# A catch-up schedule for the context matmuls ahead of each block's output projection

**Trace summary.** One profiled execution on the slowest core, in us unless ns is written; L12 is line 12 of the kernel. 1 busy time (PEld: TensorE's weight loads), 2 busy tenths in 40 slices (PEclk: granted clock), 3 DMA queues, 4 the chain that ended last, 5 costly groups with the idle time before them and its releaser, 6 DMA issues.

```text
span 1237.7 us, 38896 instructions
## 1 busy us (share of the span) xinstructions
PE 1211.8 (98%) x15776; PEld 786.0 (64%) x15776; DVE 1180.5 (95%) x648; ACT 864.8 (70%) x1975; POOL 1144.8 (92%) x809
## 2 busy tenths in 40 slices
PE   6999999999999999999999999999999999999997
PEld 4367666666666666666666666666666666666665
DVE  8446999999999999999999999999999999999998
ACT  5535777777777677777777677777777777777773
POOL 5427999999999999999999999999999999999997
PEclk9999999999999999999999999999999999999999
DMA  2510001000110100000011100110011100000000
GB/s 79 124 45 28 29 28 36 36 27 28 36 68 35 38 36 32 25 33 36 34 51 44 47 30 25 36 36 31 23 52 60 37 29 36 36 29 25 36 28 19
DMA packets 32995, 47.73 MB, mean 39 GB/s; under 512 B 14384, under 2 KB 18608, under 8 KB 32944
## 3 DMA queue, kind: packets, MB, share of 16 engines
q1 hardware_dynamic: 32512, 46.60, 11.0%
q10 hardware_dynamic: 432, 0.40, 0.1%
HBM read 26.03 MB, written 4.19 MB: 24 GB/s over the span
## 4 chain that ended last, share of the span: by engine, by line
PE 93%; DVE 5%; ACT 2%; issue 1%; ACTq 0%; DVEq 0%
PE context_bank L1069 25%; PE scores L1011 22%; PE normalizers L1081 22%; PE scores L1041 17%; DVE mx L821 2%; PE scores L981 2%; PE context_bank L955 1%; PE scores L971 1%; DVE ex L829 1%; DVE ex L837 1%; PE scores L911 1%; ACT ex L644 0%; PE scores L976 0%; ACT ex L647 0%; PE context_bank L927 0%
## 5 line engine op out<-in xcount | busy, mean ns | idle before, releaser
L507 POOL TENSOR_TENSOR xnT<-ex 128x1024 f32<-128x1024 f32 x256 | 618.7, 2417 | 49.6 <-ACT ex L650 49.5
L821 DVE TENSOR_REDUCE mx<-scores 128x128 bf16<-128x2048 f32 x256 | 584.6, 2284 | 16.0 <-PE scores L1011 15.8
L829 DVE TENSOR_TENSOR ex<-ex,normalizers 128x2048 f32<-128x2048 f32 x250 | 569.2, 2277 | 2.7 <-ACT normalizers L613 2.5
L1069 PE MATMUL context_bank<-ex,v_st 128*32 128x128 f32 x8192 | 378.0, 281 | 4.4 <-DVE ex L837 3.9
L512 POOL TENSOR_TENSOR w_sb<-xnT 128x512 f32<-128x512 f32 x256 | 327.5, 1279 | 20.1
L1011 PE MATMUL scores<-q_st,k_st 72*128 72x128 bf16 x4096 | 326.3, 221 | 3.6 <-ACT ex L644 2.5
L1011 PEld LDWEIGHTS scores<-q_st,k_st 72*128 72x128 bf16 x4096 | 231.5, 98 | 115.0 <-issue 88.7
L1081 PE MATMUL normalizers<-w_sb,ident 128*128 128x128 f32 x2048 | 295.2, 287 | 1.4 <-POOL w_sb L512 0.7
L1069 PEld LDWEIGHTS context_bank<-ex,v_st 128*32 128x32 f32 x8192 | 178.3, 108 | 165.6 <-issue 108.4
L1081 PEld LDWEIGHTS normalizers<-w_sb,ident 128*128 128x128 f32 x2048 | 247.8, 191 | 56.2 <-issue 34.8
L1041 PE MATMUL scores<-mx,neg_ident 128*128 128x512 bf16 x1024 | 264.0, 380 | 1.6 <-DVE mx L821 1.6
(11 more groups left out here) (119 smaller groups left out, 296.5 us busy)
## 6 DMA issues: line engine op xcount, KB each, us to landing
k_st<-k_parts SPq DMA_DIRECT2D x64, 288.0 KB
v_st<-v_pad SPq DMA_DIRECT2D x64, 256.0 KB, 2.4
q_st<-q_parts SPq DMA_DIRECT2D x48, 96.0 KB
k_parts<-ex SPq DMA_DIRECT2D x12, 128.0 KB, 2.3
q_parts<-ex SPq DMA_DIRECT2D x12, 128.0 KB, 2.4
x_sb<-x SPq DMA_DIRECT2D x4, 256.0 KB, 5.1
out<-hid SPq DMA_DIRECT2D x3, 256.0 KB, 2.6
w_sb<-w SPq DMA_DIRECT2D x1, 640.0 KB, 3.7
```

What stands on the lines that cost most here:

```text
L507: pool.tensor_tensor(sum2[:, j % 2, :], e[:, 0:1024], e[:, 1024:2048], ALU.add).then_inc(s_pair, 1)
L821: dve.tensor_reduce(mx[:, par, :], all_heads(par), AX.X, ALU.max).then_inc(s_m, 1)
L829: dve.tensor_tensor(e, e, r, ALU.mult).then_inc(s_p, 1)
L1069: ins = pe.matmul(ps_c[32 * jj:32 * jj + 32, P * s:P * s + P], v_st[:, (k // QS) % 2, h, :], ex[:, k % EBUF, P * h:P * h + P], start=False ...
```

**Starting point.**

| what | value |
|---|---|
| median of 3 timed runs | 1241.6 us (1239.8 to 1241.73) |
| the profiled execution: its own time, its span | 1239.52 us, 1237.7 us |
| TensorE (PE) busy | 1211.8 us, 98% |
| VectorE (DVE) busy | 1180.5 us, 95% |
| GpSimd (POOL) busy | 1144.8 us, 92% |
| ScalarE (ACT) busy | 864.8 us, 70% |
| chain that ended last, by engine | PE 93%, DVE 5%, ACT 2% |
| VectorE's idle time ahead of the three output additions, all waiting on the projection | 3.3 us, longest 1.1 us |

**Reference program.**

```python
xn = _layernorm(x)
Q, K, V = proj(xn, Wq, bq), proj(xn, Wk, bk), proj(xn, Wv, bv)   # [1, 16 heads, 2048, 8]
scores = jnp.einsum('bhqd,bhkd->bhqk', Q, K) * scale
attn = jax.nn.softmax(scores, axis=1)                            # over the heads
context = jnp.einsum('bhqk,bhkd->bhqd', attn, V)
attention = jnp.einsum('bsd,ed->bse', context.transpose(0, 2, 1, 3).reshape(B, S, 128), Wo) + bo
return x + attention + ffn(xn)
```

**Patch.** In the first body of each block but the first, the contexts of the old block's last seven units are reordered. Steps 1 to 4 take five quarters each instead of four, the fifth one from the following unit; step 5 takes the four quarters of the last unit, and step 6 takes none. The copy, the projection and the output addition, which came in steps 6 and 7, now all come in step 6: the copy directly behind the large exponential, the projection behind the sum over heads, and the addition between VectorE's maximum and its multiplication. Step 7 opens the bank and takes its four quarters in two halves, on both sides of the sum over heads, instead of all at its end.

```diff
--- before.py
+++ after.py
@@ -648,6 +648,8 @@
                                ).then_inc(s_e3, 1)
                 act.wait_ge(s_sub01, u + 1)
                 act.activation(e[:, 0:1024], own_heads(par), ACT.Exp, scale=SCALE).then_inc(s_e01, 1)
+                if first and j == CTX_LAG - 1 and not (isinstance(qb, int) and qb == 0):
+                    context_out(u - CTX_LAG, qb - 1)
                 pairs = qb * (PER_BLOCK // 2) + pair * (BODY // 2)
                 if j % 2 == 1 and exists(u - 3) and not exact(u - 3):
                     add_two(pairs + (j - 3) // 2 + 1)
@@ -663,8 +665,6 @@
                     act.copy(last_pair_of(LAST), pair_of(rr, LAST)).then_inc(s_rc, 2)
                 if exists(u - 1) and not exact(u - 1):
                     rough_reciprocal(u - 1, j - 1)
-                if first and j == CTX_LAG - 1 and not (isinstance(qb, int) and qb == 0):
-                    context_out(u - CTX_LAG, qb - 1)
 
             blocks(act, step)
             act.wait_ge(s_rl, 1)
@@ -866,14 +866,14 @@
                 u = u0 + j
                 if exists(u + 1):
                     max_over_heads(u + 1, (j + 1) % 2)
+                if first and j == CTX_LAG - 1 and not (isinstance(qb, int) and qb == 0):
+                    finish(qb - 1)
                 if exists(u - LAG) and not (isinstance(u, int) and u - LAG >= LAST):
                     probabilities(u - LAG, j - LAG)
                 if isinstance(u, int) and u < CTX_LAG and u % 2 == 0:
                     if u == 0:
                         dve.wait_ge(s_xbo, 1)
                     add_mlp(DOWN_ORDER[u // 2], u // 2 + 1)
-                if first and j == CTX_LAG - 1 and not (isinstance(qb, int) and qb == 0):
-                    finish(qb - 1)
 
             blocks(dve, step)
             last_reciprocals(LAST_EXACT)
@@ -1047,7 +1047,15 @@
                 minus_max(0)
                 minus_max(1).then_inc(s_sub01, 1)
 
-            def context(u, k, opens, qb, pair, quarters=range(4)):
+            def open_context(qb):
+
+                wait(pe, s_fin, qb)
+                if isinstance(qb, int) and qb == 0:
+                    pe.wait_ge(s_base, 4)
+                pe.matmul(ps_c[:, :], zeros[:, :], neg_ident[:, :].unsqueeze(1).broadcast_to(
+                    [P, 4, P]), start=True, stop=True, skip_group_check=True)
+
+            def context(u, k, qb, pair, quarters=range(4)):
 
                 pe.wait_ge(s_p, u + 1)
                 if k % QS == 0:
@@ -1055,13 +1063,6 @@
                         pe.wait_ge(s_v[(k // QS) % 2], 16 * (u // BODY + 1))
                     else:
                         pe.wait_ge(s_v[(k // QS) % 2], 16 * (qb * PAIRS + pair + (-1 if k < 0 else 0) + 1))
-                if opens:
-
-                    wait(pe, s_fin, qb)
-                    if isinstance(qb, int) and qb == 0:
-                        pe.wait_ge(s_base, 4)
-                    pe.matmul(ps_c[:, :], zeros[:, :], neg_ident[:, :].unsqueeze(1).broadcast_to(
-                        [P, 4, P]), start=True, stop=True, skip_group_check=True)
                 s = k % QS
                 for i in quarters:
                     for jj in range(4):
@@ -1111,36 +1112,54 @@
                 down_quarter(2 * u + 2)
                 down_quarter(2 * u + 3)
 
+
+            EACH_STEP = (((0,), ()), ((1, 2), ()), ((3,), ()))
+            NOTHING = (((), ()), ((), ()), ((), ()))
+
+            AFTER_A_BLOCK = {
+                1: (((0,), ()), ((1, 2), ()), ((3,), (0,))),
+                2: (((1,), ()), ((2, 3), ()), ((), (0, 1))),
+                3: (((2,), ()), ((3,), (0,)), ((), (1, 2))),
+                4: (((3,), ()), ((), (0, 1)), ((), (2, 3))),
+                5: (((), ()), ((), (0, 1)), ((), (2, 3))),
+                6: NOTHING}
+            BLOCK_OPENS = (((), ()), ((0, 1), ()), ((2, 3), ()))
+
             def step(u0, j, qb, pair, first):
                 u = u0 + j
                 later = first and not (isinstance(qb, int) and qb == 0)
+                past, k = u - CTX_LAG, j - CTX_LAG
                 opens = first and j == CTX_LAG
-                past, k = u - CTX_LAG, j - CTX_LAG
-
-                filling = exists(past) and not opens
+                places = BLOCK_OPENS if opens else AFTER_A_BLOCK.get(j, EACH_STEP) if later else \
+                    EACH_STEP if exists(past) else NOTHING
+
+
+                def contexts(place):
+
+                    for du in range(2):
+                        if places[place][du]:
+                            context(past + du, k + du, qb, pair, places[place][du])
+
                 shift(u, j)
-                if filling:
-                    context(past, k, False, qb, pair, (0,))
+                contexts(0)
                 if exists(u + 1):
                     pe.wait_ge(s_e2, u + 1)
                     scores(j + 1, 2)
                     pe.wait_ge(s_e3, u + 1)
                     scores(j + 1, 3).then_inc(s_sc, 1)
-                if filling:
-                    context(past, k, False, qb, pair, (1, 2))
+                if opens:
+                    open_context(qb)
+                contexts(1)
                 if isinstance(u, int) and u < CTX_LAG:
                     mlp_rest(u)
-                if later and opens:
-                    project(qb - 1)
                 if exists(u - 1):
                     z_sum(u - 1, j - 1)
-                if filling:
-                    context(past, k, False, qb, pair, (3,))
+                if later and j == CTX_LAG - 1:
+                    project(qb - 1)
+                contexts(2)
                 if exists(u + 2):
                     pe.wait_ge(s_e01, u + 1)
                     own_scores(u0, j, 2, qb, pair)
-                if exists(past) and opens:
-                    context(past, k, True, qb, pair)
 
             blocks(pe, step)
             for u in range(UNITS - CTX_LAG, UNITS):
@@ -1149,7 +1168,7 @@
                     pe.wait_ge(s_zc, UNITS - 1)
                     z_sum(UNITS - 1, BODY - 1)
                 wait(pe, s_pg, u - LAST_EXACT + 1)
-                context(u, u - UNITS + BODY, False, NB - 1, PAIRS - 1)
+                context(u, u - UNITS + BODY, NB - 1, PAIRS - 1)
             for half in range(2):
                 pe.wait_ge(s_ctx, NB + half)
                 for t in range(2):
```

**Predicted.** VectorE and TensorE together were taken to bound block ends; each gains 1.09 us and gives back about 1.05 us, 0.1 us over three. With slightly more from possible hidden slack, it said 1241.0 us, between 1238.4 and 1242.8 us.

**After the run.** About level: a run takes 0.15% more time than it did.

The changed kernel took 1242.73 us (median of 22 runs, 1240.08 to 1243.76), the kernel before 1240.31 us in runs beside it (22 runs, 1239.63 to 1242.16). The ratio is 1.0015, 95% interval [1.0008, 1.0021]: a small loss, about 1.9 us by the ratio, where a gain of 0.6 us was forecast.

What follows compares the result with a forecast made beforehand.

Steps and rivals of the forecast that it cites:

- The gain at a block end: At three block ends, VectorE's wait for the projection before the output addition vanishes: 1.09 us each, 3.3 us in all.
- The price at a block end: Five steps at each block end: an added quarter on TensorE without slack costs 0.21 us, 1.05 us a block.
- the strongest rival, quarters that fit into hidden slack: At block ends, added quarters fit into slack hidden by modelled matmul ends: 3.3 us gained, 1238.3 us; chance 0.18.
- The step that failed: Step 7: bank opening and contexts precede the next shift; VectorE's addition, shifting the next maximum by 0.60 us, should hide it.
- its slower end: At block ends, each added quarter costs a whole 0.36 us chunk or waits for its probabilities: about 1243 us; chance 0.05.

**Why the prediction was right at the block ends and wrong in sum.**

**The main cause of the loss** is not at the three block ends that the change was about. It is step 7 of the first block: the change moved the opening of the context bank from the end of that step to a place ahead of the sum over heads, for every block. In block 0 this opening must wait for VectorE's last addition of the feed-forward part. TensorE stood idle 0.98 us for it, and about 1 us behind this idle time its granted clock fell to half (0.50 of full), so that the sum over heads took 1.86 us instead of 1.09 us. The distance of two maxima on VectorE, 4.39 us before, became 6.69 us: 2.30 us lost, once. Putting only this step back gave 4.39 us again and a time that could not be told from the kernel before (ratio 1.0002 [0.9993, 1.0011]); moving only this step in the kernel before gave 6.76 us and a slower kernel (1.0025 [1.0016, 1.0034]).

**The gain at a block end was right.** The forecast was that the output addition's wait for the projection, 1.09 us at each of three block ends, would vanish. It did: no idle time stands before the addition, and the maxima gain 1.18 us there.

**The price at a block end was right.** The forecast was five steps with one more quarter of context in a place without slack, 0.21 us each. Measured were 0.22 us in each of the five, at all three ends. So TensorE's busy time in these steps was real, though its matmul ends are modelled; the strongest rival, quarters that fit into hidden slack, is ruled out. Per block end 0.08 us were gained, where the forecast had 0.04 us.

**The step that failed.** The forecast said that step 7 carries the opening of the bank and its contexts ahead of the next shift, and that VectorE's output addition should hide this. That was argued for blocks 1 to 3 and holds there. Block 0 goes through the same new order without an output addition. The addition that it has in step 6, the last one of the feed-forward part, still stands behind VectorE's multiplication, and the opening, now earlier, waits for it. So the forecast put the new order of step 7 at nothing, and in block 0 it cost 2.30 us: +2.30 - 0.24 = +2.06 us in all, or a ratio of 1.0017, against a measured 1.0015 [1.0008, 1.0021].

**The size was luck.** The measured 1242.73 us lies just inside the forecast's range of 1238.4 to 1242.8 us, but for no reason that the forecast gave: its slower end stood for added quarters at a whole chunk of 0.36 us each, and they cost 0.22 us. The forecast also counted from 1241.6 us, while the kernel before took 1240.31 us beside the changed one; from 1241.6 us the same 2.42 us would have led to 1244.0 us. Two of its figures do not follow from its sum either: 0.1 us less than 1241.6 us is 1241.5 and not 1241.0 us, and no run showed the slack from which the rest was to come; 0.36 us a quarter would give 1241.6 + 3 x (5 x 0.36 - 1.09) = 1243.7 and not about 1243 us.

**Three parts of the missing term.** The clock's share can be read from the start of the opening to the next maximum. That took 127.98 - 121.43 = 6.55 us in the changed kernel, where the clock fell, and 5.00 us in two kernels with the same order on TensorE, where it did not: one with three useless matmuls put into the wait (125.14 - 120.14), one with the feed-forward addition moved ahead of VectorE's multiplication, into time in which VectorE waited for ScalarE (125.36 - 120.36). So the lowered clock cost 1.55 us. In the second of these kernels there was no wait either, and the maxima were 4.59 us apart: the order alone costs 0.20 us. The remaining 0.55 us are the wait itself. The useless matmuls brought the two maxima 6.69 - 5.45 = 1.24 us closer and not 1.55 us, because the opening came 0.31 us later behind them. Each of these figures comes from one profiled execution.

**What is not the change's.** The profiled execution of the changed kernel is 3.7 us longer, but 1.64 us of that arise before the first maximum, with a fall of the clock near 24 us, in code that the change leaves alone. Such falls are seen near 24 us in three of the six traces (the changed kernel, the one with only the opening moved, the one with the addition moved ahead) and near 1230 us in all four of the experiments' traces, but in neither place in the kernel before. The mean clock (granted, over the span; 1.000 is full speed throughout) differed between executions of the kernel before as well: of 33, 14 had 1.000, 10 had 0.999, 1 had 0.998 and 8 had 0.997, and the median time of the last group was 1.95 us over that of the first (1239.165 against 1237.215 us). Of the changed kernel's 22 executions none had 1.000, 5 had 0.999, 1 had 0.998 and 16 had 0.997 or 0.996. One fall lowers the mean by about 0.0014, so by this estimate most of them had a second fall beside that of step 7. The clocks of the kernel before in the runs beside these are not on record, so whether the change makes falls elsewhere more frequent, and how much of the 1.0015 that would be, stays open.

**What to carry to other kernels.**

When a reordering is meant for one place of a loop, look for every other place that runs through the same code, above all the first pass, where the waits are others; here a move worth 0.08 us at three block ends cost 2.30 us once in a block that the argument had left out. Before an instruction with a wait goes ahead of work that has none, find who releases it and when, in each pass. A short wait on TensorE can cost more than its length when the clock falls behind it (here an idle 0.98 us and the fall behind it cost 2.30 - 0.20 = 2.10 us), so look at the granted clock in short stretches around each new wait, and set the starts of one repeated instruction of two traces against each other to find where a small difference arises.

**What the runs showed of the hardware that was not expected.**

In step 7 of the first block of the changed kernel, TensorE's clock fell to half behind gaps of only 0.28 us and 0.98 us, with TensorE working on both sides of them; in the kernel before, gaps of 0.28 us and 0.47 us in the same step left it at 1.00. It was back at 1.00 in the stretch from 126 to 127 us. The fall does not come every time: where only the opening of this step was moved, the profiled execution showed it, but one of 11 had a mean clock of 1.000. And near 24 us the clock of the changed kernel fell although TensorE had been idle only 0.24 us in the stretch from 16 to 23 us; in the kernel before, with 0.20 us idle in the same code, it stayed at 1.00. The Trainium skill, "TensorE: Matmul & The Clock Gate", Part 1, says that the clock has two levels, half and full (a third is reported there only once three cores of a die are busy, and this kernel uses one); the trace agrees, with 0.50 and 1.00 in the stretches that no change of level cuts.

Useless matmuls made a step shorter: about 0.77 us of them (120.14 - 119.37), put into a wait, brought the next maximum 1.24 us closer.
